# Folding each frame's 256 samples to 128 ahead of the token product

**Trace summary.** The page is one execution under the profiler, slowest core; times in us unless marked ns, Lnnn a source line. Parts: engine busy times, 40 slices in busy tenths (PEclk is TensorE's granted clock), DMA queues, the critical chain, the costliest instruction groups (busy, mean ns, idle before and its releaser), DMA issues.

```text
span 869.4 us, 21822 instructions
## 1 busy us (share of the span) xinstructions
PE 759.7 (87%) x6614; PEld 656.6 (76%) x6615; DVE 605.3 (70%) x2363; ACT 444.0 (51%) x711; POOL 574.6 (66%) x554
## 2 busy tenths in 40 slices
PE   5589999999999999999877569999999898989870
PEld 4478888788888788887655359989889787888770
DVE  5177988888888988889884675545455465766654
ACT  1446776666766666666653234444444343444330
POOL 2020378777787677777777777777777766776770
PEclk9799999999999999999997779999999989999995
DMA  7000022222122221411111343333333578889886
GB/s 281 24 23 24 14 61 65 58 61 54 46 61 61 59 57 42 108 37 41 36 38 44 88 108 106 105 107 101 107 103 107 139 184 211 211 219 228 219 195 156
DMA packets 104388, 86.78 MB, mean 100 GB/s; under 512 B 12790, under 2 KB 94116, under 8 KB 104055
## 3 DMA queue, kind: packets, MB, share of 16 engines
q1 hardware_dynamic: 81328, 47.53, 23.1%
q0 software_dynamic: 16192, 31.30, 12.2%
q10 hardware_dynamic: 6791, 6.99, 2.5%
HBM read 44.78 MB, written 42.32 MB: 100 GB/s over the span
## 4 chain that ended last, share of the span: by engine, by line
PE 26%; DMA 9%; issue 8%; DVE 5%; POOL 4%; SPq 3%; ACT 1%; POOLq 0%; DVEq 0%; ACTq 0%
PE bank L1362 6%; PE bank L1100 4%; PE bank L1101 4%; PE bank L1102 4%; POOL results L500 4%; DMA results<-state,x_in 3%; DMA x_in<-routed 3%; PE bank L1249 2%; PE bank L1340 2%; DMA xn<-routed 1%; DMA results<-state,xn 1%; SPq L409 1%; ACT xn_t L569 1%; SPq L407 1%; PE bank L1225 1%
## 5 line engine op out<-in xcount | busy, mean ns | idle before, releaser
L460 POOL DMA_INDIRECT routed<-rows,dst x256 | 268.2, 1047 | 113.5 <-issue 112.8
L500 POOL DMA_INDIRECT results<-state,x_in x190 | 189.7, 999 | 66.6 <-issue 51.6
L672 ACT COPY q_t<-bank 128x512 f16<-128x512 f16 x125 | 73.0, 585 | 186.0 <-PE bank L1340 181.1
L1100 PE MATMUL bank<-q_t,w_h 128*128 128x256 f16 x500 | 138.6, 277 | 0.5 <-ACT q_t L672 0.5
L1101 PE MATMUL bank<-q_t,w_h 128*128 128x256 f16 x500 | 138.2, 276 | 0.0
L1102 PE MATMUL bank<-q_t,w_l 128*128 128x256 f16 x500 | 138.2, 276 | 0.0
L1058 DVE TENSOR_TENSOR xn_t<-q_dec,bank 128x512 f32<-128x512 f32 x62 | 42.5, 686 | 63.5 <-ACT q_dec L679 62.5
L1058 DVE TENSOR_TENSOR q_dec<-q_t,bank 128x512 f32<-128x512 f32 x63 | 43.2, 686 | 50.3 <-ACT q_t L679 48.9
L1069 DVE TENSOR_SCALAR state<-bank,x_in 128x128 f32<-128x128 f32 x190 | 57.8, 346 | 23.5 <-PE bank L1362 10.6
L500 POOL DMA_INDIRECT results<-state,xn x60 | 58.3, 972 | 19.1 <-issue 17.4
L1362 PE MATMUL bank<-w_s,q_dec 128*128 x504 | 68.5, 280 | 2.2 <-DVE q_dec L1058 2.2
(11 more groups left out here) (161 smaller groups left out, 1876.2 us busy)
## 6 DMA issues: line engine op xcount, KB each, us to landing
x_in<-routed SPq DMA_DIRECT2D x95, 132.0 KB
x_in<-x_t SPq DMA_DIRECT2D x16, 480.5 KB, 3.7
xn_v<-results SPq DMA_DIRECT2D x14, 420.0 KB
xn_dec<-results SPq DMA_DIRECT2D x14, 420.0 KB
out<-resid SPq DMA_DIRECT2D x10, 420.0 KB
routed<-rows,dst POOLq DMA_INDIRECT x256
xn<-routed SPq DMA_DIRECT2D x30, 132.0 KB
results<-state,x_in POOLq DMA_INDIRECT x190
```

What stands on the lines that cost most here:

```text
L460: nc.gpsimd.indirect_dma_start(routed, bass.IndirectOffsetOnAxis(dst[v][:, n:n + 1], 0), rows[v][:, k, j, :], None, bounds_check=ROWS - 1, ...
L500: nc.gpsimd.indirect_dma_start(results, bass.IndirectOffsetOnAxis(xg[v][:, j, C:C + 1].bitcast(I32), 0), y_s[v % YS][:, j, :], None, bound ...
L672: nc.scalar.copy(xg_t[v % 2], P_T[v % 2][:].bitcast(F16)[:, 0:2 * R].rearrange("p (h r) -> p h r", h=2)).then_inc(xg_t_ready, 1)
L1100: nc.tensor.matmul(to, w_high, x[:, 0, :], start=True, stop=False)
```

**Starting point.**

- time, median of 3: 873.46 us (871.88 to 874.42)
- the profiled execution: 871.25 us, span 869.4 us
- granted TensorE clock, mean: 0.951
- TensorE busy: 759.7 us (87%)
- VectorE busy: 605.3 us (70%)
- ScalarE busy: 444.0 us (51%)
- GpSimd busy: 574.6 us (66%)

**Reference program.**

```python
n_frames = (T - L2) // hop + 1                     # L2 = 256, hop = 128
frames = x[:, idx]                                 # idx = 128 f + 0..255
W = sqrt(4 / 128) * cos(outer(n + 0.5 + 64, pi / 128 * (k + 0.5)))
h = einsum('bfl,l,lk->bfk', frames, sin(pi * (n + 0.5) / 256), W)
h = h + attention(layernorm(h))                    # decayed keys, strictly causal
h = h + ffn(layernorm(h))                          # shared expert + top 2 of 8 experts
```

**Patch.** The host lays out each frame's samples twice: 128 "near" and 128 "far" ones, the latter in mirrored order. The cosine matrix has the same rows for both up to sign, so VectorE adds far, scaled by one number per partition, onto near in one operation over 960 columns at the start of its pass, and TensorE makes each token tile by one product. The far half has its own buffer, x_mirror, loaded once the fold of the batch before has read it. To make room, xn_dec has one buffer in place of two, and the later uses of the second one go to x_mirror.

```diff
-        x_in = [sb(f"x_in{u}", [C, CHUNKS]) for u in range(2)]
+        x_in = [sb(f"x_in{u}", [C, PTOK]) for u in range(2)]
+        x_mirror = sb("x_mirror", [C, TILES, C])
...
-        xn_dec = [sb(f"xn_dec{u}", [L, TILES, C]) for u in range(2)]
+        xn_dec = sb("xn_dec", [L, TILES, C])
...
-                    sp.dma_start(x_in[u][:], x_t[:, b, :]).then_inc(x_loaded[u], 16)
+                    sp.dma_start(x_in[u][:], x_t[:, b, 0, :]).then_inc(x_loaded[u], 16)
+                    if positive(b):
+                        sp.wait_ge(x_folded, b)
+                    sp.dma_start(x_mirrored, x_t[:, b, 1, :]).then_inc(x_loaded[u], 16)
...
-                    if positive(2 * b - 2):
-                        act.wait_ge(g_psum, 2 * b - 2)
-                    nc.scalar.activation(xn_dec[v][:], xn[0:L], ACT.Copy, scale=mask[:, 0:1]).then_inc(xn_dec_ready, 1)
+                    if positive(2 * b):
+                        act.wait_ge(g_psum, 2 * b)
+                    nc.scalar.activation(xn_dec[:], xn[0:L], ACT.Copy, scale=mask[:, 0:1]).then_inc(xn_dec_ready, 1)
...
+                def fold(b, u, used):
+                    if isinstance(b, int) and b == 0:
+                        dve.wait_ge(w_loaded, 16 * LOADS)
+                    dve.wait_ge(x_loaded[u], 32 * used + 32)
+                    nc.vector.scalar_tensor_tensor(out=x_in[u][:], in0=x_mirrored, scalar=mirror_share, in1=x_in[u][:],
+                                                   op0=ALU.mult, op1=ALU.add).then_inc(x_folded, 1)
...
+                if s1:
+                    fold(*s1)
                 if s5:
                     add_half(s5[0], 1, P_H, y_psum, y_added)
...
                     if o == 0:
-                        pe.wait_ge(x_loaded[u], 16 * pair + 16)
+                        pe.wait_ge(x_folded, b + 1)
...
-                        nc.tensor.matmul(P_H[0:L, j * C:(j + 1) * C], x_in[u][:, m:m + L], w_tok_s[:, 0, :], start=True, stop=False)
-                        last = nc.tensor.matmul(P_H[0:L, j * C:(j + 1) * C], x_in[u][:, m + 1:m + 1 + L], w_tok_s[:, 1, :], start=False, stop=True)
+                        last = nc.tensor.matmul(P_H[0:L, j * C:(j + 1) * C], x_in[u][:, m:m + L], w_tok_s, start=True, stop=True)
...
-                        last = nc.tensor.matmul(P_G[:, n * C:(n + 1) * C], xn_dec[v][:, c, :], xn_v[v][:, c, :], start=True, stop=True)
+                        last = nc.tensor.matmul(P_G[:, n * C:(n + 1) * C], xn_dec[:, c, :], xn_v[v][:, c, :], start=True, stop=True)
```

**Outcome.** Change in run time: +0.38%.

The kernel with the fold takes 874.89 us (median of 11 runs, 872.99 to 877.89) against 873.09 us for the kernel before in the same sessions (11 runs, 869.70 to 874.84). The ratio is 1.0038, 95% interval 1.0021 to 1.0055: slower by 0.2 to 0.6%. (The quotient of the two medians, 1.0021, lies at the lower end of that interval.) The profiled execution has a span of 872.1 us.

What follows compares the result with a forecast made beforehand. The prediction took a loop of GpSimd's rstd and sends, ScalarE's norm and VectorE's low half and places, without TensorE, to bound the steady passes: 873.5 + 6 (start) - 4.5 (passes 1 to 3) = 875 us, range 861 to 881.

Steps and rivals of the forecast that it cites:

- The period is closed without TensorE, a steady pass keeps 26.8 us: Steady passes, about 92 to 400 us: a chain from rstd to rstd without TensorE work sets the period, staying about 26.8 us.
- TensorE merely waits more: Steady passes: the 1.75 us of TensorE work removed per batch only becomes waiting; the pass stays about 26.8 us.
- The rival of the prediction: Steady passes: TensorE, busy 26.1 of 27 us, paces; 1 us per pass in twelve gives 863 us; faster by over 0.3%: 0.34.
- The start loses about 6 us, as the first statistics now follow the first batch's fold, tokens and copies: Kernel start, after VectorE's constants: fold 1.2, token halves 1.7 and 1.0, copies 2 us, about 6 us lost.
- Passes 1 to 3, in which GpSimd sends nothing, give back about 4.5 us of TensorE's work: Early passes without GpSimd sends: each can give back up to 1.75 us of TensorE work, about 4.5 us together.
- The fold takes 1.1 to 1.3 us and is done just before VectorE's low half: VectorE, each batch: 960-column fold takes 1.1 to 1.3 us beside ScalarE's 3.2 us norm, just done before the low half.
- one buffer of decayed keys costs nothing: Decayed keys' buffer: having one costs nothing, because its reader is done a pass earlier.

**Why the time was forecast within its range, and which steps missed.**

**The main cause.** The change takes half of the token work, some 28 us by start spacing, off TensorE, and the time did not fall (ratio 1.0038) for two reasons. First, TensorE paced a steady pass at 26.80 us, but a loop that holds no TensorE work stood just under it: GpSimd's rstd (the power that gives the norm's scale), ScalarE's norm and split, VectorE's low half and places, eleven of GpSimd's sends with the second rstd between them. With the token work halved this loop takes over at 26.41 us, so 0.39 us come through out of 1.75 in a steady pass, and 1.79 us in all from batch 4 to 15. Second, the first batch's fold sits behind VectorE's constants, and everything starts 6.65 us later (first rstd at 29.30 in place of 22.65 us). Both were shown by runs: with the first fold alone put ahead of the constants the kernel took 869.96 us in place of 874.89; with one of GpSimd's sends moved out of the loop it took 867.39 us, and the pass 25.87 us. The two were not tried together.

**"The period is closed without TensorE, a steady pass keeps 26.8 us": wrong, by its cause and by 0.39 us.** I had read the loop link by link: each link began when the one before it ended, and they added up to the period. They do, but a second loop, TensorE's own list of work, had nearly the same length, and links that fit tightly don't say which of two equal loops paces the other. The same send moved in the kernel before left the spacing of TensorE's token products at 26.81 us, to the hundredth, and the time at 0.9984 of before (0.9966 to 1.0001), while VectorE's waits for TensorE's shared-expert product grew from 6.6 to 11.8 us in 250 us. With one of the two products left out of the kernel before and no fold, the pass did fall, to 26.54 us. There was a sign in the trace of before: TensorE waited for the norm once in 250 us (0.8 us). In the kernel after it waits for it ten times (5.5 us). With both products made beside the fold TensorE's spacing was 26.81 us again, so it is not the fold on VectorE that ate TensorE's saving in the steady passes.

**"TensorE merely waits more": right after the change.** The rival of the prediction, that TensorE paced the passes and 1 us of each would come through (863 us), had the right pacer for the kernel before and the wrong size: 0.39 us in a steady pass.

**"The start loses about 6 us, as the first statistics now follow the first batch's fold, tokens and copies": right in its path and its total, not in its terms.** It lost 6.65 us, made of the parts named: fold 1.21, tokens 2.03 and 2.06, two copies of 0.59 and the gaps between. The token halves were priced at 1.7 and 1.0 us "on a slow clock" and took 4.09 together; a half takes 1.04 us in a steady pass. The granted clock of TensorE is 1.00 in the rows of that stretch, so a slow clock is not what they show, and why a half took twice as long stays open. The copies were priced at 2 us. Two errors offset each other here.

**"Passes 1 to 3, in which GpSimd sends nothing, give back about 4.5 us of TensorE's work": wrong.** They gave back nothing: the distance was 6.65 us at batch 0 and 6.93 at batch 4. With one product and no fold they gave back 1.6 us, so the term was too large even without the fold. In these passes TensorE works between waits for other engines, and an instruction less before such a wait is no gain: without the second product its wait for the norm grew from 7.0 to 10.2 us between 23 and 117 us. The fold itself cost time there. From the rstd of batch 1 to that of batch 2 the four kernels with a fold took 20.2 to 20.9 us, the three without 19.1 to 19.2 us; VectorE has the fold (1.21 us) in its list there, between a piece of its constants and the attention's state.

**The sum.** Forecast for the start, the early and the steady passes were 6 - 4.5 + 0; measured were 6.65 + 0.28 - 1.79 (batch 4 to 15), and 5.12 us at the first result that is sent. Two misses, early passes too good and steady passes too bad, partly cancelled. The span ends only 2.7 us later, as the experts' stage, for which the forecast has no term, took 350.2 us from that send to the end in place of 352.6. That 875 us came so near is luck in both. The first 125 of that stage's sends took 158.3 us in both; the difference lies in the second half, where results are loaded back. One of the buffers they are loaded into differs, but a difference of this size comes without it: with the old buffers the kernel before with one product and no fold took 350.8 us, and the one with a send moved 353.5. What sets this spread stays open.

**"The fold takes 1.1 to 1.3 us and is done just before VectorE's low half": right.** It took 1.21 us, and the low half still waited 0.38 us for ScalarE's split. That one buffer of decayed keys costs nothing was not tried by itself.

**What to carry to other kernels.**

An engine that is busy for 26 of 27 us may well be the pacer, and relieving it still gives only the distance to the next loop: look for that loop before pricing the saving, by adding up the links of each chain that returns to its own start. Where two loops are equally long, shorten each by itself in a trial; the one that moves the period paces. Take the period from an instruction of each engine in question: one that is off the pacing loop wanders (rstd from 25.71 to 27.26 us) while the pacer keeps its spacing (26.81 us). Work moved to another engine also needs a look at the first pass, where that engine may have a long list of constants ahead of it.

**What the runs showed of the hardware.**

One of GpSimd's indirect sends, 0.99 to 1.00 us as a rule and 1.06 us right behind an rstd, took 2.04 us there when it began 0.10 us behind the start of VectorE's fold (232.76 against 232.66 us), and another took 1.43 us beside the low half; both VectorE operations read two tensors from SBUF. It is not peculiar to the fold: in a pass of the kernel before in which a VectorE operation of 1.22 us on two tensors stood at that place (119.21 us), the send behind the rstd (119.32 us) took 2.04 us too. The Trainium skill, "SBUF — State Buffer", section "SBUF: two separate sides", says that a VectorE operation with two SBUF inputs and a GpSimd operation that reads SBUF take turns on a shared pair of ports; the send that grew by 0.98 us, from 1.06 to 2.04, beside a fold of 1.21 agrees. The delay falls on sends that stand ahead of GpSimd's wait for the places, and with TensorE's old work put back beside the fold TensorE's spacing was 26.81 us, the old one, so that it cost the pass nothing there.
